# Causal mask of one attention layer moved from TensorE to VectorE and GpSimd, and transposed keys without padding

### What is the reference?

```python
q = (x @ Wq.T).reshape(B, T, NH, hd).transpose(0, 2, 1, 3)   # B, T = 4, 512; NH, hd = 16, 16
k = (x @ Wk.T).reshape(B, T, NH, hd).transpose(0, 2, 1, 3)
v = (x @ Wv.T).reshape(B, T, NH, hd).transpose(0, 2, 1, 3)
att = jnp.einsum('bhtd,bhsd->bhts', q, k) / jnp.sqrt(hd)
att = att + jnp.triu(jnp.full((T, T), neg), k=1)
z = jnp.einsum('bhts,bhsd->bhtd', jax.nn.softmax(att, axis=-1), v)
...
scale = jnp.mean(jnp.abs(w)) + EPS                            # ternary weights of the feed-forward after it
q = jnp.clip(jnp.round(w / scale), -1.0, 1.0) * scale
```

### What was edited?

The two mask products per head and unit go. On the `score` side VectorE adds a row of mask and takes the maximum in one instruction per head. On the `scoreT` side GpSimd zeroes the upper part of the 128x128 diagonal block of the exponentials of both heads, and TensorE's value product waits for that. The transposed keys, which lay in two tensors with one half zeroed each, lie in one, and each head's product reads its own 64 partitions of queries and keys. GpSimd's ternary work of the first sequence is called at three places between these selects.

```diff
+BELOW_AT = (("scoreT", 1, 0), ("scoreT", 2, 0), ("scoreT", 4, 0))
@@ GpSimd
-                for k in range(3):
-                    pool.wait_ge(abs_summed, k + 1)
-                    pool.partition_all_reduce(abstot[:, k:k + 1], abssum[:, k:k + 1], P,
...
+            def split_ternary(k):
+                pool.wait_ge(abs_summed, k + 1)
+                pool.partition_all_reduce(abstot[:, k:k + 1], abssum[:, k:k + 1], P,
+                                          bass.bass_isa.ReduceOp.add).then_inc(scale_step, 1)
...
+                pool.tensor_scalar(below[:, k % 2], stage[:, (UP + k) % 2], tnhalf[:, k:k + 1], 1.0,
+                                   ALU.is_lt, ALU.mult).then_inc(below_done, 1)
+            def cut(b, first):
+                for event in ORDER:
+                    kind, p, u = event
+                    if kind != "scoreT":
+                        continue
+                    n = TJ * p + u
+                    if first and event in BELOW_AT:
+                        split_ternary(BELOW_AT.index(event))
+                    pool.wait_ge(exp_done, b * 32 + n + 1)
+                    at = slice(n % PT_SLOTS, n % PT_SLOTS + 1)
+                    pool.tensor_tensor(cut_fence[:, at], epsc[:, 0:1], epsc[:, 0:1], ALU.add)
+                    block = pt[:, n % PT_SLOTS, :, 0:P]
+                    pool.affine_select(out=block, in_=block, compare_op=ALU.is_ge, fill=0.0, base=0,
+                                       pattern=[[0, 2], [1, P]], channel_multiplier=-1).then_inc(cut_done, 1)
...
             pads()
             prepare_weights()
+            cut(0, True)
             pool.wait_ge(bias_loaded, 64)
             with pool.Fori(0, B - 1) as b:
                 rest(b, True)
+                cut(b + 1, False)
@@ VectorE
-                        dve.tensor_copy(kb[P // 2:P, p % 4], ps[P // 2:P, T_BANK]).then_inc(turn_read, 1)
...
-                        dve.tensor_reduce(negm[:, p % 2, u], ps[:, 2 * s:2 * s + 2, 0:P * (u + 1)], X, ALU.max,
-                                          negate=True).then_inc(max_done, 1)
+                        dve.memset(score_fence[:, s:s + 1], 0.0)
+                        w = P * (u + 1)
+                        for h in range(2):
+                            top = dve.tensor_tensor_reduce(
+                                out=ps[:, 2 * s + h, 0:w], in0=ps[:, 2 * s + h, 0:w], in1=mask_row[:, T - w:T], scale=1.0,
+                                scalar=NEG, op0=ALU.add, op1=ALU.max, accum_out=rowmax[:, p % 2, u, h:h + 1])
+                        top.then_inc(max_done, 1)
@@ ScalarE
-                            to = ka[0:P // 2, p % 4]
+                            to = kt[:, p % 4]
@@ TensorE
-                        for h, keys in enumerate((ka, kb)):
+                        for h in range(2):
+                            head = slice(HS * h, HS * (h + 1))
                             if kind == "score":
-                                w, d = P * (u + 1), P * u
-                                pe.matmul(ps[:, 2 * s + h, 0:w], q1[:, p % 2, P * u:P * (u + 1)],
-                                          keys[:, p % 4, 0:w], start=True, stop=False)
-                                mm = pe.matmul(ps[:, 2 * s + h, d:d + P], identb[:], mask_q[:],
-                                               start=False, stop=True)
+                                w = P * (u + 1)
+                                mm = pe.matmul(ps[:, 2 * s + h, 0:w], q1[head, p % 2, P * u:P * (u + 1)],
+                                               kt[head, p % 4, 0:w], start=True, stop=True)
                             else:
                                 w = T - P * u
-                                pe.matmul(ps[:, 2 * s + h, 0:w], keys[:, p % 4, P * u:P * (u + 1)],
-                                          q2[:, p % 2, P * u:T], start=True, stop=False)
-                                mm = pe.matmul(ps[:, 2 * s + h, 0:P], identb[:], mask_k[:],
-                                               start=False, stop=True)
+                                mm = pe.matmul(ps[:, 2 * s + h, 0:w], kt[head, p % 4, P * u:P * (u + 1)],
+                                               q2[head, p % 2, P * u:T], start=True, stop=True)
...
                     elif kind == "value":
...
-                        pe.wait_ge(exp_done, b * 32 + n + 1)
+                        pe.wait_ge(cut_done, b * 32 + n + 1)
```

More of the change, by code:

```diff
@@ L49 @@
 LAG = 2
+PT_SLOTS = 3
 T_BANK, PO_BANK = 6, 7
@@ L86 @@
 TURNS = [x for x in ORDER if x[0].startswith("turn")]
-TURN_READS = {"turn_k": 2, "turn_q": 1, "turn_shifted_q": 1, "turn_out": 1}
+TURN_READS = {"turn_k": 1, "turn_q": 1, "turn_shifted_q": 1, "turn_out": 1}
 N_TURN_READS = sum(TURN_READS[k] for k, _, _ in TURNS)
 TERNARY_AT = ((4, 0), (5, 3), (7, 3))
+BELOW_AT = (("scoreT", 1, 0), ("scoreT", 2, 0), ("scoreT", 4, 0))
 ABS_AT = (("scoreT", 0, 0), ("scoreT", 1, 0), ("scoreT", 3, 0))
@@ L202, in layers @@
         bo = sb("bo", [P, D])
-        identb = sb("identb", [P, P], BF16)
-        mask_q = sb("mask_q", [P, P], BF16)
-        mask_k = sb("mask_k", [P, P], BF16)
+        mask_row = sb("mask_row", [P, T])
+        score_fence = sb("score_fence", [P, 3])
+        cut_fence = sb("cut_fence", [P, PT_SLOTS])
         epsc = sb("epsc", [P, TJ])
@@ L215, in layers @@
         vh = sb("vh", [P, TJ, NH, 32])
-        ka = sb("ka", [P, 4, T], F32R)
-        kb = sb("kb", [P, 4, T], F32R)
+        kt = sb("kt", [P, 4, T], F32R)
         qv = sb("qv", [P, 4 * T], F32R)
-        pt = sb("pt", [P, 3, 2, T])
+        pt = sb("pt", [P, PT_SLOTS, 2, T])
         ot = sb("ot", [P, 2, T])
@@ L227, in layers @@
         rstd = sb("rstd", [P, 2, TJ])
-        negm = sb("negm", [P, 2, TJ, 2])
+        rowmax = sb("rowmax", [P, 2, TJ, 2])
         zinv = sb("zinv", [P, TJ, 4])
@@ L297, in layers @@
         exp_done = sem("exp_done")
+        cut_done = sem("cut_done")
         pv_done = sem("pv_done")
@@ L337, in layers @@
         elog_done = sem("elog_done")
-        N_CONSTS = 13
+        N_CONSTS = 9
         block = ctx.enter_context(nc.Block())
@@ L409, in _ @@
             pool.memset(ident[:], 0.0).then_inc(const_zero, 1)
-            pool.memset(identb[:], 0.0).then_inc(const_zero, 1)
-            pool.memset(mask_q[:], 0.0).then_inc(const_zero, 1)
-            pool.memset(mask_k[:], 0.0).then_inc(const_zero, 1)
+            pool.memset(mask_row[:], 0.0).then_inc(const_zero, 1)
             pool.memset(epsc[:], EPS).then_inc(consts, 1)
             pool.memset(halfc[:], -0.5).then_inc(consts, 1)
[L415 to L420, removed]
+            pool.wait_ge(const_zero, 2)
+            pool.affine_select(out=ident[:], in_=ident[:], compare_op=ALU.not_equal, fill=1.0, base=0,
                                pattern=[[-1, P]], channel_multiplier=1).then_inc(consts, 1)
-            pool.affine_select(out=mask_k[:], in_=mask_k[:], compare_op=ALU.is_ge, fill=NEG, base=0,
-                               pattern=[[1, P]], channel_multiplier=-1).then_inc(consts, 1)
+            pool.affine_select(out=mask_row[:, T - P:T], in_=mask_row[:, T - P:T], compare_op=ALU.is_ge, fill=NEG,
+                               base=0, pattern=[[-1, P]], channel_multiplier=1).then_inc(consts, 1)
             pool.wait_ge(consts, 2)
@@ L427, in _ @@
             pool.memset(vh[:, :, :, HD + 1:32], 0.0).then_inc(consts, 1)
[L429 to L433, removed]
             pool.memset(score[:, :, NE:LOGIT_PAD], NEG).then_inc(consts, 1)
@@ L466, in prepare_weights @@
-                pool.tensor_tensor(tsgd[:], tscale[:, 1:2], tscale[:, 2:3], ALU.mult).then_inc(ternary, 1)
+            def split_ternary(k):
+                pool.wait_ge(abs_summed, k + 1)
+                pool.partition_all_reduce(abstot[:, k:k + 1], abssum[:, k:k + 1], P,
+                                          bass.bass_isa.ReduceOp.add).then_inc(scale_step, 1)
+                pool.wait_ge(scale_step, 4 * k + 1)
+                pool.tensor_scalar(tscale[:, k:k + 1], abstot[:, k:k + 1], 1.0 / (FF * D), TEPS,
+                                   ALU.mult, ALU.add).then_inc(scale_step, 1)
+                pool.wait_ge(scale_step, 4 * k + 2)
+                pool.tensor_scalar(thalf[:, k:k + 1], tscale[:, k:k + 1], 0.5, 0.0,
+                                   ALU.mult, ALU.add).then_inc(scale_step, 1)
+                pool.tensor_scalar(tnhalf[:, k:k + 1], tscale[:, k:k + 1], -0.5, 0.0,
+                                   ALU.mult, ALU.add).then_inc(scale_step, 1)
+                pool.wait_ge(scale_step, 4 * k + 4)
+                if k == 2:
+                    pool.wait_ge(split_end, 5)
+                pool.tensor_scalar(below[:, k % 2], stage[:, (UP + k) % 2], tnhalf[:, k:k + 1], 1.0,
+                                   ALU.is_lt, ALU.mult).then_inc(below_done, 1)
@@ L494, in rest @@
                 rstd_of(b * 3 + 3, 1)
+            def cut(b, first):
[12 more added lines that the diff above has]
```

(27 more changed lines are left out.)

### What does the profiler show before the change?

One profiled execution on the slowest core, in us unless ns is written; L12 is line 12 of the kernel. 1 busy time (PEld: TensorE's weight loads), 2 busy tenths in 40 slices (PEclk: granted clock), 3 DMA queues, 4 the chain that ended last, 5 costly groups with the idle time before them and its releaser, 6 DMA issues. The chain is left out here.

```text
span 1104.4 us, 15673 instructions
## 1 busy us (share of the span) xinstructions
PE 1000.9 (91%) x5480; PEld 758.9 (69%) x5480; DVE 562.6 (51%) x1133; ACT 490.8 (44%) x809; POOL 302.0 (27%) x281
## 2 busy tenths in 40 slices
PE   5888898899798998888997896989999999999997
PEld 4654687554686664777554784868888888888885
DVE  4575456652466653465653354334444544544544
ACT  3553345454344454444544342334444444444442
POOL 7053141000331000321000402433444433444431
PEclk9898899999899999899999986999999999999999
DMA  4110000100101000101001011563222333222302
GB/s 135 42 40 1 20 1 20 39 1 1 34 1 36 22 1 9 26 1 58 1 1 14 1 58 57 90 161 125 65 77 67 104 104 102 61 80 71 104 1 77
DMA packets 26102, 52.71 MB, mean 48 GB/s; under 512 B 1920, under 2 KB 20992, under 8 KB 22720
## 3 DMA queue, kind: packets, MB, share of 16 engines
q1 hardware_dynamic: 24704, 46.30, 14.4%
q10 hardware_dynamic: 1344, 5.64, 2.1%
HBM read 42.10 MB, written 5.64 MB: 43 GB/s over the span
## 5 line engine op out<-in xcount | busy, mean ns | idle before, releaser
L1315 POOL TENSOR_TENSOR ys<-y,ys 128x512 fp32r<-128x512 f32 x96 | 124.6, 1298 | 239.1 <-ACT ys L1354 239.1
L1440 PE MATMUL ps<-xt,w_odd 128*128 128x512 f32 x576 | 143.8, 399 | 5.0 <-DVE y L1400 5.0
L582 DVE TENSOR_REDUCE negm<-ps 128x2 f32<-128x256 f32 (+3 forms) x128 | 104.3, 822 | 77.4 <-PE ps L1037 76.5
L1440 PE MATMUL ps<-xt,big 128*128 128x512 f32 x576 | 142.1, 397 | 0.7 <-PEq L177 0.7
L1440 PEld LDWEIGHTS ps<-xt,w_odd 128*128 128x128 f32 x576 | 109.1, 190 | 31.7 <-DVE y L1400 5.4
L1440 PEld LDWEIGHTS ps<-xt,big 128*128 128x128 f32 x576 | 110.2, 191 | 25.7 <-issue 1.0
L1394 DVE TENSOR_TENSOR gate<-ps,h 128x512 f32<-128x512 f32 x88 | 60.9, 692 | 123.6 <-ACT h L1342 123.6
L820 ACT ACTIVATE pt<-ps 128x1024 f32<-128x1024 f32 (+3 forms) x128 | 89.2, 703 | 69.0 <-PE ps L1043 68.7
L403 POOL TENSOR_TENSOR vareps<-mv,epsc 128x2 f32<-128x2 f32 x32 | 7.0, 218 | 347.9 <-DVE mv L520 347.9
L1400 DVE TENSOR_TENSOR y<-routing,act_h 128x512 f32<-128x512 f32 x88 | 64.9, 738 | 72.7 <-ACT act_h L1344 64.2
L1354 ACT ACTIVATE ys<-y 128x512 fp32r<-128x512 f32 x96 | 60.9, 634 | 90.6 <-DVE y L1400 84.3
(11 more groups left out here) (179 smaller groups left out, 1810.0 us busy)
## 6 DMA issues: line engine op xcount, KB each, us to landing
routing<-routing_kept SPq DMA_DIRECT2D x22, 1024.0 KB
wstage<-w_in SPq DMA_DIRECT2D x36, 256.0 KB, 3.0
xt<-xt ACTq DMA_DIRECT2D x4, 1024.0 KB, 4.7
xin<-x_in SPq DMA_DIRECT2D x4, 512.0 KB, 4.3
x_kept<-xres SPq DMA_DIRECT2D x4, 512.0 KB, 2.9
x<-x_kept SPq DMA_DIRECT2D x1, 2048.0 KB, 27.5
out<-x SPq DMA_DIRECT2D x4, 512.0 KB, 3.5
stage<-wqkv_in SPq DMA_DIRECT2D x2, 768.0 KB, 4.7
```

What stands on the lines that cost most here:

```text
L582: dve.tensor_reduce(negm[:, p % 2, u], ps[:, 2 * s:2 * s + 2, 0:P * (u + 1)], X, ALU.max, negate=True).then_inc(max_done, 1)
L1315: pool.tensor_tensor(ys[:, n % 4, 1], y[:, n % 2], ys[:, n % 4, 0].bitcast(F32), ALU.subtract)\
L1440: mm = pe.matmul(ps[:, 3 * r + k], w13s[slot][:, l, k, kh, P * s:P * (s + 1)], xt4[:, 2 * KH * c + KH * q + kh], start=i == 0, stop=i == l ...
```

### What were the times without the change?

| | before |
|---|---|
| time, median of 3 | 1105.41 us |
| the profiled execution: span | 1104.4 us |
| PE busy | 1000.9 us (91%) |
| DVE busy | 562.6 us (51%) |
| ACT busy | 490.8 us (44%) |
| POOL busy | 302.0 us (27%) |
| DVE row maximum, L582, 128 of four widths | 104.3 us, mean 822 ns |
| ACT exponential, L820, 128 of four widths | 89.2 us, mean 703 ns |
| PE value products, L1057, 512 records | 91.8 us, mean 446 ns |
| DVE tensor_tensor with a PSUM operand, 128x512, L1394 | mean 692 ns |

### What was expected?

TensorE was taken to set the attention's pace. Stalls 37 us, less 8 of earlier waits, plus 3 for the clock, less 19 of gain, gave +13 us: 1118 us, range 1100 to 1134 for 8 times in 10.

### Faster or slower?

New time over old: 1.0386, so slower.

The kernel after took 1147.73 us, the median of 4 runs (1146.38 to 1151.27), against 1106.01 us for the kernel before in the same comparison: a ratio of 1.0386, 95% interval 1.0362 to 1.0409. It is 41.7 us slower. I had forecast 1118 us, 13 us slower, with a range that ended at 1134 us.

What follows compares the result with a forecast made beforehand.

Steps and rivals of the forecast that it cites:

- The mechanism: First sequence: ternary steps precede selects in GpSimd's order; TensorE has about 3 us other work, so each stalls it some 12 us.
- GpSimd's ternary step runs from 45.35 to 60.93 us, 15.6 us: GpSimd, first sequence: all-reduce, scalars and comparison of one ternary step were taken to last 15.6 us.
- the 37 us of the sum: First sequence: TensorE's stalls at the three ternary steps, some 12 us each, were to cost 37 us in all.
- The gain: Attention, all 32 pairs of heads: 0.6 us of the 1.4 us per pair kept, giving back 19 us.
- 8 us of earlier waits that fall away: First sequence: about 8 us of the earlier kernel's waits for the same ternary work were to disappear.
- the clock: TensorE's clock drops after long idling; this was to add perhaps 3 us.
- the 1.4 us that I put on the mask products: TensorE, attention: 16 mask products per pair at about 0.085 us each, 1.4 us; 44 us at most over 32 pairs.
- the half-height products' overlap: TensorE, attention: the two heads' half-height products may overlap; little counted for it, no size given.
- The 0.7 us that I put on one select: Between exponential and value product: select, fence and hand-over add some 0.7 us, part of it again at the first value product.
- The 0.40 us that I read as a wait of the last value product before: Kernel before, attention: a pair's last value product was said to wait 0.40 us for ScalarE already.
- VectorE's part: Attention: eight add-and-maximum instructions cost about as much as the four reduces and key copy removed, staying under the pair's time.

### Why was the prediction right in direction and wrong in size?

The main cause of the loss: GpSimd took its work in order, the ternary steps of the first sequence stood in that order ahead of the selects (its zeroing of masked exponentials) that TensorE's value products need, and each of the three steps held GpSimd for about 21 us. TensorE stood idle for 18.50, 19.05 and 17.12 us, 54.7 us in all, and the first sequence's attention went from 87.6 to 135.8 us. With the selects of that sequence alone left out, and the rest of the change kept, the kernel took 1097.15 us instead of 1147.73.

- The mechanism was right. I had said that three steps stall TensorE by their length less about 3 us of other work. With the all-reduce taken out of the step, and nothing else moved, the first step and its stall both became 13.0 us shorter (21.1 to 8.1, and 18.50 to 5.53), a slack of 2.6 us, and the kernel took 1108.83 us. The slack was 2.6 us at the second step as well and 4.2 us at the third.
- The failed step is the term "GpSimd's ternary step runs from 45.35 to 60.93 us, 15.6 us". It was read at the first of the three steps, where GpSimd had stood idle for 21.21 us ahead of the all-reduce, so that whatever the all-reduce does before its record lay within that idle time. Wherever GpSimd comes straight from other work, 5.6 to 6.2 us without a record stand ahead of the all-reduce: 5.77 and 5.82 us at the second and third step of the kernel before, and 5.63 us at the first step after the change. The step is 21.1 us, the stalls 54.7 us instead of the 37 us of the sum. The Trainium skill has a rule that may bear on it: GPSIMD Engine Reference, section Instruction dispatch, says that the first call to a freshly loaded kernel on GpSimd costs some 6 us more, with no instruction in the profile to show it. The traces agree on the size and on its being invisible, but show it at each of the second and third calls too; that it is this load is not shown by any run.
- The gain was put on the wrong pairs. I kept 0.6 us for each of 32 pairs, 19 us. The four middle pairs of a later sequence gained more, 0.8 to 1.0 us each, 3.8 us in all; the first three pairs and the end of a sequence together gained nothing and became 0.5 to 1.1 us longer. There, in the second sequence for one, TensorE waits for selects (1.71 and 1.56 us, where it waited 0.52 us each time for ScalarE before) and for VectorE's maxima (0.81 and 1.13 us). In all, the three later sequences gained 3.3, 2.9 and 2.7 us, 8.9 us.
- The first sequence: outside its three stalls its attention took 81.1 us, 6.5 us less than before. My sum had 10 us less there (8 us of earlier waits that fall away and 5 us of gain, less 3 us for the clock). The earlier waits fall inside the stalls and come back without them: with no selects in that sequence its attention took 86.5 us against 87.6, and there, as before the change, VectorE waits for GpSimd's comparison and TensorE for VectorE (7.15 us of idle TensorE in one such wait, 5.01 before).
- What the select costs: with no selects at all the later sequences take 65.4 to 65.7 us, 11.7 us less than the 77.2 of before, or about 1.5 us per pair; so the 1.4 us that I put on the mask products was there to be had, but with the half-height products' overlap, for which I had counted little, in the same number. The selects take back 8 to 10 us of it in each sequence, about three quarters, where I had them take a little over half. In the middle pairs they take 3.4 of 7.2 us, a little under half, and the rest goes at the sequence's start and end. The 0.7 us that I put on one select was right: from the end of an exponential to its value product it was 0.70 us (46.88 to 47.58). The 0.40 us that I read as a wait of the last value product before was idle time of the weight loads; the matmuls had none there.
- The clock: I put 3 us on it. In the 3.1 us behind the first stall the granted clock is 0.50. From the start of the first value product to the start of the second, TensorE took 3.84 us there (69.19 to 73.03), 3.55 and 3.83 us behind the other two, and 2.12 us in a pair of a later sequence (275.81 to 277.93): 1.7, 1.4 and 1.7 us, 5 us in all.
- Summed up: forecast for the first sequence 37 - 8 + 3 - 5 = +27 us, measured +48.2; for the other three -14 us, measured -8.9. Both errors point the same way, and the larger one, 21 us, is mostly the 18 us that were missing in the stalls.
- VectorE's part was right in the middle pairs: its busy time went from 562.6 to 555.3 us, and once the selects were gone it did not hold a pair above 7.1 us. At the start of a sequence TensorE did wait for it, as said.

What the runs don't separate: how much of the 1.5 us per pair is the mask products and how much the two heads' products running side by side. In the trace before, the next score product starts 0.04 to 0.05 us after a mask product, instead of the 0.085 us that I took; by that the 16 of a pair come to an estimated 0.7 us, and the rest of the 1.9 us by which a middle pair became shorter without selects (8.61 to 6.72) would be the overlap.

### What carries over to other kernels?

Before an engine that does long jobs in the background is given a short job on the critical path, list the long jobs that will stand ahead of it in its order; the stall of each is its length less the other work that the waiting engine has. Measure such a job between the end of the work before it and the start of the work after it, at more than one place, and not from its first record: an occurrence that follows a long idle time hides whatever the job does before its record begins. A hand-over to a third engine inside a chain of short steps costs its latency at every step in which the receiver has no slack: here it took back about three quarters of what the change had freed over a whole sequence, and a little under half in the middle pairs, where TensorE has other work.

### What did the runs show of the hardware that was not expected?

A partition all-reduce on GpSimd, recorded as 0.40 us, took about 13 us of the engine: 5.6 to 6.2 us ahead of its record, where other work came before it, and 7.0 to 7.7 us behind it, both shown as "issue". With a copy in its place the step was 13.0 us shorter.

Two heads' products on 64 partitions each run side by side: both heads' 512-column products together held TensorE's queue for 0.28 us (281.81 to 282.09 after the change), while before the change a single one held it for 0.32 us (235.49 to 235.81, L1041; L1043 is the mask product):

```profile
235.49 0.48 PE L1041 MATMUL ps<-qv,ka 128*128 128x512 f32 x1
...
235.81 0.23 PE L1043 MATMUL ps<-mask_k,identb 128*128 128x128 bf16 x1
...
235.85 0.48 PE L1041 MATMUL ps<-qv,kb 128*128 128x512 f32 x1
```

The Trainium skill, TensorEngine Tiling (Array Packing), section Key Properties, says that different tiles can execute in parallel; the trace agrees.

GpSimd and VectorE can block each other for whole instructions. A VectorE instruction on 8 elements per partition, 0.17 us elsewhere, took 6.52 us beside GpSimd's comparison of 2048 elements and ended within 0.1 us of it (it began at 75.16 us and the comparison at 74.47, with the selects of the first sequence left out). Not every VectorE instruction is held: in the kernel before, a row maximum of 1024 elements read from PSUM took 1.23 us at 100.30 us, beside the same comparison (96.81 to 103.99), as it does elsewhere. The block works the other way round too, in the timeline of the kernel after:

```profile
111.89 2.35 DVE L605 SCALAR_TENSOR_TENSOR tgate<-stage,thalf,below 128x2048 fp32r<-128x2048 f32 x1
...
111.99 2.52 POOL L497 TENSOR_SCALAR_AFFINE_SELECT pt<-pt 128x256 f32<-128x256 f32 x1
...
114.56 0.64 PE L1062 MATMUL ps<-pt,vh 128*32 128x128 f32 x4 [2.51 <-POOL pt L497]
```

That select takes 0.41 us at other times; here it ended 0.27 us after VectorE's instruction, and TensorE waited 2.51 us for it. The Trainium skill, SBUF — State Buffer, section SBUF: two separate sides, describes this as an exclusive lock on a port pair that the two engines share, held for the full instruction; the trace agrees in both directions.
